# Three small f32 products of an attention and routing stage: two or four array tiles side by side, against one after another

## The chip, the cores and the metric

The kernel runs on one core of one Trainium2 chip. The metric is the device time of one execution in microseconds; lower is better. Three runs of the kernel before gave 1607.35, 1610.32 and 1610.68 us; the median is 1610.32 us. One execution, the one of 1610.68 us, was also recorded by the profiler: its span, from the first to the last recorded instruction, is 1608.6 us.

## The reference

The program is one gated block with four stages, on x of 16 sequences of 256 tokens and 512 features. The change touches the first stage and the routing of the second:

```python
x = x + jnp.tanh(g_xattn[0]) * _L0_xattn_ref(_layernorm(x, axis=-1), ctx_1024, ...)   # strided attention, 16 heads
x = x + jnp.tanh(g_ffn[0]) * _L0_ffn_ref(_layernorm(x, axis=-1), controller, f1, f2, bias)
x = x + jnp.tanh(g_xattn[1]) * _L1_xattn_ref(_layernorm(x, axis=-1), ctx_1024, ctx_1024, mask)
x = x + jnp.tanh(g_ffn[1]) * _L1_ffn_ref(_layernorm(x, axis=-1), ln_g, ln_b, w1, w2)  # int8 / ternary, quantiles

# in _L0_xattn_ref: a query sees itself, and every key whose index (or whose own index) is a multiple of 32
allowed = (i[:, None] == i[None, :]) | (jnp.minimum(i[:, None], i[None, :]) % stride == 0)
# in _L0_ffn_ref: 16 tokens form a group; each of 64 slots (16 experts x 4) takes the token with the largest logit
logits = jnp.einsum('...btd,des->...btes', grouped, controller)
logits = logits + tie
perm = (logits == jnp.max(logits, axis=-3, keepdims=True)).astype(x.dtype)
```

## The kernel before

The program is a row of phases, each closed by a barrier over all engines. The change lies in `phase1` alone. It computes the first attention for all 16 sequences, and for each the second layer norm, the routing table `perm` (which token each of the 64 slots takes) and a three-way bf16 split of the normalised rows (`parts`, written to `xparts` in memory for the next phase).

Phase 1 is a software pipeline written out by hand: `step(b, par, F, M, T, L)` issues the work of three sequences in one go. F is the front of sequence b (transposes of context and normalised x, the K, V and Q projections), M the middle of sequence b-1 (scores, softmax, attention output, output projection, `x1`), T the tail of sequence b-2 (layer norm, transposes `x2T`, routing logits, `perm`). `schedule` peels the first two steps (b = 0 with F only, b = 1 with F and M), runs steps 2 to 15 with F, M and T, and ends with b = 16 (M and T) and b = 17 (T only). Every engine has its own copy of the step as a list of instructions in program order; waits on semaphores join them. A sequence has NT = 2 tiles of P = 128 tokens and C = 4 chunks of 128 features.

What the change and the prediction speak of, all in the step:

- **O** (TensorE, line 439): the attention over the 8 strided keys, for all 16 heads at once. Its contraction runs over 128 rows, 16 heads x 8 keys, against `vbd`, a matrix that is zero outside the 32 columns of a row's own head. Rows 0 to 63 (heads 0 to 7) have values only in columns 0 to 255, rows 64 to 127 only in 256 to 511. The kernel before uses that: four products of 64 rows and 256 columns, `u` choosing the half of the rows and the half of the columns, in banks `bO[:, u]`.
- **R** (line 448): the output of the queries at multiples of 32, summed over two key tiles t; one product for each of the four chunks c puts 32 output rows at partitions 32c. The loop has t outside and c inside.
- **S** (line 459): the routing logits, summed over four chunks c. The product has 64 output rows (slots); tile t of the tokens lies at partitions 64t, so the logits of a sequence are a square of 128 partitions (t, slot) and 128 tokens.
- VectorE adds the tie break (`lt`, line 755), takes the maximum in groups of 16 tokens (`gm`, line 758) and compares (`pmT`, line 760); TensorE turns `pmT` by one bf16 transpose (line 326, `turn`), and ScalarE copies the result to `perm` (line 579).
- VectorE adds the queries' own share to O (`attn`, line 750, after one wait for O). TensorE turns `oR` and `attn` (line 326), ScalarE and VectorE split the turned tiles in high and low parts (`atT`, lines 505 and 646), VectorE puts the strided queries' rows in (lines 764 to 774) and signals `atT_global`, and TensorE projects them (`rows_of("o", ...)`, line 342, tiles `Wo` and `atT`).
- SP writes `parts` to memory when POOL's last subtraction (line 626) is done, and POOL waits for O before it may overwrite `vbd`.

The large products of the step (`three`, line 342) run in f32r, O, R and S in f32. PSUM's eight banks are all taken: T0, T1, M0, M1, S, R and two for O.

Of the kernel before, what the change touches and what calls it, by code (L numbers as in the profile page):

```python
# [22 lines left out]
P = 128  # L23
# [107 lines left out]
def shape_constants():  # L131

    p = np.arange(P)
    g8 = np.arange(G)
    h16 = np.arange(H)
    f = np.float32
    tok = np.arange(NT)[None, :] * P + p[:, None]
    return {
        "c_ident": np.eye(P, dtype=f),

        "c_headmask": np.repeat((p[:, None] // DK == np.arange(HC)[None]).astype(f), G, axis=1),

        "c_gmask": np.where(STRIDE * g8[None, None, :] < tok[:, :, None], 0, NEG).astype(f).reshape(P, NT * G),
        "c_rowmask": (p[:, None] % STRIDE != 0).astype(f),

        "c_vmask": (np.arange(D)[None, :] // DK == p[:, None] // G).astype(f),

        "c_rmask": np.where((np.arange(S)[None, :] >= STRIDE * (p[:, None] % G)) | (np.arange(S)[None, :] % STRIDE == 0), 0, NEG).astype(f),
        "c_tie": np.tile(np.linspace(0.0, 1e-06, NE, dtype=f), (P, GR)),
        "c_bits": np.tile((1 << np.arange(30, -1, -1)).astype(np.int32), (P, 1)),  # L150
        "c_quads": np.tile(np.array(radix_four(), dtype=np.int64).astype(np.uint32).view(np.int32).reshape(1, -1), (P, 1)),
        "c_ibits": np.tile((1 << np.arange(16, -1, -1)).astype(f), (P, 1)),
        "c_groupmask": (p[:, None] // NE == np.arange(GR)[None]).astype(f),
    }


def phase1(nc, x, ctx, gx, Wq, bq, Wk, bk, Wv, bv, Wo, bo, ctrl, K, x_mid, xparts, perm, groupmask, vg_d):
# [5 lines left out]
    with ExitStack() as es:  # L163
# [6 lines left out]
        rowmask = sbt("rowmask", [P, 1])  # L170
        vmask = sbt("vmask", [P, D])
        rmask = sbt("rmask", [P, S])
        tie = sbt("tie", [P, P])
        ctrl_s = sbt("ctrl", [P, C, SL])
        bqT, bkT = sbt("bqT", [P, C]), sbt("bkT", [P, C])
        bvb, tgbo = sbt("bvb", [P, D]), sbt("tgbo", [P, D])
# [49 lines left out]
        flat = lambda a: (a if len(a.shape) == 3 else a[:, :, :]).rearrange("p h g -> p (h g)")  # L226
        part = lambda k: parts[:, :, :, k, :].rearrange("p c t k -> p t c k")
        x2c, r1c = [a[:, :, :].rearrange("p t (c k) -> p t c k", c=C) for a in (x2, r1)]
        lt, gm = sbt("lt", [P, P]), sbt("gm", [P, GR])
        pmT = sbt("pmT", [P, P], BF16)  # L230

        ps = lambda n: es.enter_context(nc.psum_tensor("p1_" + n, [P, 512], F32))
        bT0, bT1, bM0, bM1, bS, bR = [ps(n) for n in ("T0", "T1", "M0", "M1", "S", "R")]
        bO = es.enter_context(nc.psum_tensor("p1_O", [P, 2, NT, D // 2], F32))
        bT, bM = (bT0, bT1), (bM0, bM1)

        names = """x_in0 x_in1 c_in0 c_in1 dve_step var1 rstd1 norm1 xb_done T_full ctx_high xn_high at_high
            ctxT xnT x2T pT atT atT_global perm_done gmask_in M_full kT_done qT_done V_done x1_done qk_ready
# [83 lines left out]
        def _(pe):  # L322
# [39 lines left out]
            def step(b, par, F, M, T, L):  # L362
# [66 lines left out]
                if M:  # L429
                    if n.named("pT"):  # L430
                        pe.wait_ge(*n.mark("pT"))
                    pe.wait_ge(s["vbd_done"], n.next(s["vbd_done"]))
                    for t in range(NT):
                        if n.named(f"O{t}"):
                            pe.wait_ge(*n.mark(f"O{t}"))
                    for t in range(NT):
                        for u in range(2):
                            heads, cols = slice(u * P // 2, (u + 1) * P // 2), slice(u * D // 2, (u + 1) * D // 2)
                            mm = pe.matmul(bO[:, u, t, :], pT[heads, t, :], vbd[heads, cols], start=True, stop=True)
                    mm.then_inc(s["O_full"], 1)  # L440
                    for t in range(NT):
                        n.expect(f"O{t}", s["attn_done"])

                    if n.named("R"):
                        pe.wait_ge(*n.mark("R"))
                    for t in range(NT):
                        for c in range(C):
                            mm = pe.matmul(bR[c * HC * G:(c + 1) * HC * G, 0:P], pT[:, 2 + t, c * HC * G:(c + 1) * HC * G],
                                           V[1 - par][:, t, c * P:(c + 1) * P], start=(t == 0), stop=(t == NT - 1))
                    mm.then_inc(s["R_full"], 1)  # L450
                    n.expect("R", s["oR_done"])
                if T:
                    if n.named("x2T"):
                        pe.wait_ge(*n.mark("x2T"))
                    if n.named("S"):
                        pe.wait_ge(*n.mark("S"))
                    for c in range(C):
                        for t in range(NT):
                            mm = pe.matmul(bS[t * SL:(t + 1) * SL, 0:P], ctrl_s[:, c, :], x2T[:, c, t * P:(t + 1) * P], start=(c == 0), stop=(c == C - 1))
                    mm.then_inc(s["logits_full"], 1)  # L460
                    n.expect("S", s["logits_taken"])
                if F:
# [18 lines left out]
                if T:  # L481
                    if n.named("T1"):
                        pe.wait_ge(*n.mark("T1"))
                    pe.wait_ge(s["pmT_done"], n.next(s["pmT_done"]))
                    n.apart()
                    permb = bT1[:, 0:NT * SL // 2].bitcast(BF16)
                    turn(permb[:, :], pmT[:, :], identb).then_inc(s["T_full"], 1)
                    n.expect("T1", s["perm_done"])
                if M:
                    pe.wait_ge(s["atT_global"], n.next(s["atT_global"]))  # L490
# [95 lines left out]
        @block.gpsimd  # L586
        def _(pool):
            n = Count(pool)

            def rstd(out, var, ready, done):  # L590
                pool.wait_ge(s[ready], n.next(s[ready]))
                pool.tensor_tensor(out[:, :], var[:, :], mhalf[:, :], ALU.pow).then_inc(s[done], 1)  # L592

            def step(b, par, F, M, T, L):
                if isinstance(b, int) and b == 0:
                    pool.wait_ge(s["tgbo_done"], 1)
                if F:

                    pool.wait_ge(s[f"x_in{par}"], n.next(s[f"x_in{par}"], 16))
                    if (used := n.reuse(s["x1_done"], 2, NT)) is not None:  # L600
                        pool.wait_ge(s["x1_done"], used)
                    pool.tensor_tensor(xb[par][:, :, :], xin[par][:, :, :],  # L602
                                       tgbo[:, :].rearrange("p (a d) -> p a d", a=1).broadcast_to([P, NT, D]), ALU.add).then_inc(s["xb_done"], 1)
                if T:
                    rstd(rs2, ve2, "var2", "rstd2")
                if M:

                    pool.wait_ge(s["p_ready"], n.next(s["p_ready"]))
                    pool.tensor_tensor(vself[:, :, :].rearrange("p t (h k) -> p (t h) k", h=H),
                                       V[1 - par][:, :, :].rearrange("p t (h k) -> p (t h) k", h=H),  # L610
                                       pself[:, :].rearrange("p (h a) -> p h a", a=1).broadcast_to([P, NT * H, DK]), ALU.mult).then_inc(s["vself_done"], 1)
                if L:
                    rstd(rs, ve, "var1", "rstd1")
                if T:
                    pool.wait_ge(s["b0_done"], n.next(s["b0_done"]))
                    pool.tensor_tensor(r1c, x2c, part(0), ALU.subtract).then_inc(s["r1_done"], 1)
                if M:
                    pool.wait_ge(s["O_full"], n.next(s["O_full"]))
                if F:
                    pool.wait_ge(s["vrep_in"], n.next(s["vrep_in"], 16))  # L620
                    pool.tensor_tensor(vbd[:, :], vrep[:, :], vmask[:, :], ALU.mult).then_inc(s["vbd_done"], 1)
                if M:
                    pool.wait_ge(s["atT_global"], n.next(s["atT_global"]))
                if T:
                    pool.wait_ge(s["b1_done"], n.next(s["b1_done"]))
                    pool.tensor_tensor(part(2), r1c, part(1), ALU.subtract).then_inc(s["b2_done"], 1)

            schedule(n, lambda b, par: rstd(rs, ve, "var1", "rstd1"), step)

        @block.vector  # L630
        def _(dve):
# [44 lines left out]
            def step(b, par, F, M, T, L):  # L676
# [68 lines left out]
                    normalise(xn, xin[1 - par], mv, rs, "rstd1", "norm1")  # L745
                if M:
                    dve.wait_ge(s["vself_done"], n.next(s["vself_done"]))
                    dve.wait_ge(s["O_full"], n.next(s["O_full"]))
                    for t in range(NT):
                        dve.tensor_tensor(attn[:, t, :].rearrange("p (u d) -> p u d", u=2), bO[:, :, t, :],  # L750
                                          vself[:, t, :].rearrange("p (u d) -> p u d", u=2), ALU.add).then_inc(s["attn_done"], 1)
                if T:

                    dve.wait_ge(s["logits_full"], n.next(s["logits_full"]))
                    dve.tensor_tensor(lt[:, :], bS[:, 0:P], tie[:, :], ALU.add).then_inc(s["logits_taken"], 1)
                    dve.wait_ge(s["logits_taken"], n.next(s["logits_taken"]))
                    groups = lambda a: a[:, :].rearrange("e (g k) -> e g k", k=NE)
                    dve.tensor_reduce(gm[:, :], groups(lt), AX.X, ALU.max).then_inc(own, 1)
# [1699 lines left out]
```

## Time and profile before

| | us |
|---|---|
| median of 3 runs | 1610.32 |
| the profiled execution | 1610.68 |
| its span | 1608.6 |
| TensorE busy | 1304.2 (81%) |
| VectorE busy | 1027.0 (64%) |
| ScalarE busy | 759.1 (47%) |
| GpSimd busy | 433.5 (27%) |
| phase 1, from the start to the barrier | about 0 to 566 |

The page cuts the span in 40 slices of 40.2 us; a digit is the share of a slice in which an engine was busy. Phase 1 is slices 1 to 14. A record on TensorE has a start that was observed and an end that is modelled, and records overlap: what an instruction costs there is the distance between starts. One f32 product leaves two records on TensorE and two weight loads, an f32r or bf16 product one. So the 128 products S of the trace stand as x256.

### The profile page before, as it was taken

The numbers are of one execution on the slowest core, as the hardware profiler recorded it, in microseconds if no ns is written. First come the engines' busy times: TensorE is split into PE (matmuls) and PEld (weight loads), VectorE is DVE, ScalarE is ACT, GpSimd is POOL, SyncE is SP. The second block draws the span as 40 slices with busy tenths as digits, with TensorE's granted clock in tenths as the row PEclk, the third lists the DMA queues.
The fourth block names the chain that finished last, engine by engine and source line by source line (L and its number), as shares of the span: only waits on it lengthen the run. The fifth ranks groups of instructions, "written<-read, shape, count | busy, mean of one in ns | idle before, by whom it ended". The sixth has DMA issues, their size and how long they took to land. (4 is left out here: it accounts for less than half of the span.)

```text
span 1608.6 us, 25261 instructions
## 1 busy us (share of the span) xinstructions
PE 1304.2 (81%) x9084; PEld 935.0 (58%) x9106; DVE 1027.0 (64%) x2374; ACT 759.1 (47%) x1145; POOL 433.5 (27%) x435
## 2 busy tenths in 40 slices
PE   6999999999999559999958999995142799244996
PEld 5788888888888347666425666664132444142442
DVE  5677667767776434444325787877396488776774
ACT  3233343434333214564323555553473555486991
POOL 1233333333333201110014878775100000000021
PEclk9999999999999769999979999997555799655998
DMA  6122231223121196885699888841300277322974
GB/s 219 45 71 73 87 105 66 73 85 105 66 73 62 49 338 223 295 314 223 249 289 275 241 229 241 229 145 40 109 1 3 111 307 305 142 79 69 419 298 157
DMA packets 100471, 261.81 MB, mean 163 GB/s; under 512 B 11120, under 2 KB 22544, under 8 KB 93200
## 3 DMA queue, kind: packets, MB, share of 16 engines
q1 hardware_dynamic: 88704, 226.82, 40.6%
q0 software_dynamic: 8688, 32.51, 6.2%
q10 hardware_dynamic: 2976, 1.14, 0.3%
q8 instruction: 60, 0.98, 0.3%
q14 instruction: 43, 0.35, 0.1%
HBM read 155.32 MB, written 105.12 MB: 162 GB/s over the span
## 5 line engine op out<-in xcount | busy, mean ns | idle before, releaser
L1203 PE MATMUL p_s<-p_rows,p_permT 128*128 128x512 f32 x256 | 132.2, 614 | 6.1 <-DMA p_rows<-inter_d 4.0
L922 PEld LDWEIGHTS p_sel<-p_pick,p_xp 128*128 128x128 bf16 x1536 | 91.4, 101 | 57.2 <-issue 32.6
L922 PE MATMUL p_sel<-p_pick,p_xp 128*128 128x128 bf16 x1536 | 102.5, 226 | 23.8 <-DVE p_pick L1044 12.5
L2267 POOL DMA_DIRECT2D p_y<-residual x8 | 10.8, 1347 | 404.8 <-POOLq L113 343.2
L1934 PE MATMUL p_z<-qT,w1T 128*128 128x512 bf16 x501 | 112.6, 385 | 3.0 <-PEq L113 2.5
L1060 DVE COPY p_selT<-p_sel 128x512 f32<-128x512 f32 x64 | 44.3, 692 | 104.6 <-PE p_sel L922 104.6
L2291 PE MATMUL p_o<-w2T,p_Gq 128*128 128x512 bf16 x376 | 85.2, 384 | 8.8 <-DVE p_Gq L2348 8.5
L1993 DVE MAX8 cand<-hid 128x8 f32<-128x128 f32 x384 | 74.7, 277 | 25.2 <-ACT hid L1981 25.2
L1934 PEld LDWEIGHTS p_z<-qT,w1T 128*128 128x128 bf16 x512 | 50.6, 99 | 64.7 <-issue 5.9
L1005 ACT ACTIVATE p_selT<-p_sel 128x512 f32<-128x512 f32 x64 | 38.2, 597 | 91.4 <-PE p_sel L922 91.4
L342 PE MATMUL p_M<-p_ctxTh,p_Wkh 128*128 128x256 f32 x256 | 76.0, 297 | 1.9 <-DVE p_Wkl L668 1.9
L342 PE MATMUL p_M<-p_xnTh,p_Wqh 128*128 128x256 f32 x256 | 75.0, 293 | 1.0 <-DVE p_V L741 1.0
L342 PE MATMUL p_M<-p_ctxTh,p_Wkl 128*128 128x256 f32 x256 | 73.2, 286 | 0.0
L342 PE MATMUL p_M<-p_ctxTl,p_Wkh 128*128 128x256 f32 x256 | 73.1, 286 | 0.0
L342 PE MATMUL p_M<-p_xnTh,p_Wql 128*128 128x256 f32 x256 | 72.0, 281 | 0.0
L342 PE MATMUL p_M<-p_xnTl,p_Wqh 128*128 128x256 f32 x256 | 71.9, 281 | 0.0
L2291 PEld LDWEIGHTS p_o<-w2T,p_Gq 128*128 128x128 bf16 x384 | 37.9, 99 | 54.8 <-DVE p_Gq L2348 8.6
L512 ACT ACTIVATE p_qT<-p_M,p_bqT 128x256 f32<-128x256 f32 x64 | 26.9, 470 | 84.1 <-PE p_M L342 84.1
L602 POOL TENSOR_TENSOR p_xb<-p_xin,p_tgbo 128x1024 f32<-128x1024 f32 x16 | 39.1, 2444 | 92.2 <-DVE p_sharedk L792 75.0
L592 POOL TENSOR_TENSOR p_rs<-p_ve,p_mhalf 128x2 f32<-128x2 f32 x32 | 22.3, 697 | 153.3 <-DVE p_ve L658 153.2
L1758 PE MATMUL q_tot<-q_cnt,q_ones 128*128 128x4 f32 x32 | 9.2, 359 | 67.0 <-DVE q_junk L1808 37.8
L1981 ACT ACTIVATE hid<-p_z,zs 128x2048 f32<-128x2048 f32 x24 | 47.2, 1967 | 33.0 <-PE p_z L1934 32.8
(335 smaller groups left out, 3910.2 us busy)
## 6 DMA issues: line engine op xcount, KB each, us to landing
inter_d<-p_stage SPq DMA_DIRECT2D x64, 512.0 KB, 4.0
p_rows<-inter_d SPq DMA_DIRECT2D x128, 256.0 KB, 5.3
activations<-hid SPq DMA_DIRECT2D x24, 1024.0 KB, 3.9
p_cin<-in_ctx_dram SPq DMA_DIRECT2D x32, 512.0 KB, 5.3
xparts<-p_parts SPq DMA_DIRECT2D x16, 768.0 KB, 3.2
hid<-activations SPq DMA_DIRECT2D x10, 1024.0 KB, 9.6
p_xp<-xparts SPq DMA_DIRECT2D x3, 3072.0 KB, 25.3
p_xin<-in_x_dram SPq DMA_DIRECT2D x16, 512.0 KB, 4.3
```

What stands on the lines that cost most here:

```text
L342: mm = pe.matmul(out, left[a][:, c, lcols], right[e][:, c, rcols], start=(k == 0), stop=(k == len(terms) - 1))
L512: a = act.activation(dst[:, c, :], bM[k][:, (c % 2) * S:(c % 2 + 1) * S], ACT.Identity, bias=bias[:, c:c + 1])
L592: pool.tensor_tensor(out[:, :], var[:, :], mhalf[:, :], ALU.pow).then_inc(s[done], 1)
L602: pool.tensor_tensor(xb[par][:, :, :], xin[par][:, :, :], tgbo[:, :].rearrange("p (a d) -> p a d", a=1).broadcast_to([P, NT, D]), ALU.add) ...
L922: mm = pe.matmul(bsel[u % 2][:, k * P:(k + 1) * P], xp[:, c, tile, r, :], pick[sb % 2][:, tile, :, :].rearrange("p s g -> p (s g)"), start ...
L1005: act.activation(*picked(q, u), ACT.Copy).then_inc(s["sel_act"], 1)
L1060: dve.tensor_copy(*picked(q, u)).then_inc(s["sel_dve"], 1)
L1203: mm = pe.matmul(bo[t][:, :], permT[b % 2][:, t, k, :], R[b % 2][:, t, k, :], start=(k == 0), stop=(k == NK - 1))
L1934: mm = pe.matmul(bank, w1T[:, c, fc * P:(fc + 1) * P], qT[:, c, bass.ds(first, TB)], start=(c == 0), stop=(c == C - 1))
L1981: act.activation(Gs[j % R][:, h * QUAD:(h + 1) * QUAD, :], bz[n % 2][:, :, :], ACT.Gelu, scale=zs[:, 0:1]).then_inc(s["gelu_done"], 1)
L1993: a = dve.max(cand[:, c:c + 8], Gs[j % R][:, :, k * OCT:(k + 1) * OCT])
L2291: mm = pe.matmul(bo[i % 2][t][:, :], Gq[n % QR][:, k, t * P:(t + 1) * P], w2T[:, h * QUAD + k, :], start=(h == 0 and k == 0), stop=(h == N ...
```

## The change

Four edits, all in phase 1. O becomes one product per token tile with the full 128 rows and 512 columns, each in a bank of its own with its own signal; VectorE waits per tile, GpSimd for both. R's two loops change places, c outside and t inside. S becomes one product of 64 slots and 256 tokens per chunk, so that `lt`, `gm`, `pmT` and the tie table are 64 partitions by 256 instead of 128 by 128, and `pmT` is turned by two transposes of 64 rows. The result is the same in all of them.

```diff
-        "c_tie": np.tile(np.linspace(0.0, 1e-06, NE, dtype=f), (P, GR)),
+        "c_tie": np.tile(np.linspace(0.0, 1e-06, NE, dtype=f), (SL, S // NE)),
...
-        lt, gm = sbt("lt", [P, P]), sbt("gm", [P, GR])
-        pmT = sbt("pmT", [P, P], BF16)
+        lt, gm = sbt("lt", [SL, S]), sbt("gm", [SL, S // NE])
+        pmT = sbt("pmT", [SL, S], BF16)
...
-        bO = es.enter_context(nc.psum_tensor("p1_O", [P, 2, NT, D // 2], F32))
+        bT0, bT1, bM0, bM1, bS, bR, bO0, bO1 = [ps(n) for n in ("T0", "T1", "M0", "M1", "S", "R", "O0", "O1")]
...
-                    for t in range(NT):
-                        for u in range(2):
-                            heads, cols = slice(u * P // 2, (u + 1) * P // 2), slice(u * D // 2, (u + 1) * D // 2)
-                            mm = pe.matmul(bO[:, u, t, :], pT[heads, t, :], vbd[heads, cols], start=True, stop=True)
-                    mm.then_inc(s["O_full"], 1)
-                    for t in range(NT):
+                        pe.matmul(bO[t][:, :], pT[:, t, :], vbd[:, :], start=True, stop=True).then_inc(s["O_full"], 1)
                         n.expect(f"O{t}", s["attn_done"])
...
-                    for t in range(NT):
-                        for c in range(C):
+                    for c in range(C):
+                        for t in range(NT):
                             mm = pe.matmul(bR[c * HC * G:(c + 1) * HC * G, 0:P], pT[:, 2 + t, c * HC * G:(c + 1) * HC * G],
                                            V[1 - par][:, t, c * P:(c + 1) * P], start=(t == 0), stop=(t == NT - 1))
...
                     for c in range(C):
-                        for t in range(NT):
-                            mm = pe.matmul(bS[t * SL:(t + 1) * SL, 0:P], ctrl_s[:, c, :], x2T[:, c, t * P:(t + 1) * P], start=(c == 0), stop=(c == C - 1))
+                        mm = pe.matmul(bS[0:SL, 0:S], ctrl_s[:, c, :], x2T[:, c, :], start=(c == 0), stop=(c == C - 1))
...
-                    turn(permb[:, :], pmT[:, :], identb).then_inc(s["T_full"], 1)
+                    for t in range(NT):
+                        mm = turn(permb[:, t * SL:(t + 1) * SL], pmT[:, t * P:(t + 1) * P], identb)
+                    mm.then_inc(s["T_full"], 1)
...
-                    dve.wait_ge(s["O_full"], n.next(s["O_full"]))
                     for t in range(NT):
-                        dve.tensor_tensor(attn[:, t, :].rearrange("p (u d) -> p u d", u=2), bO[:, :, t, :],
-                                          vself[:, t, :].rearrange("p (u d) -> p u d", u=2), ALU.add).then_inc(s["attn_done"], 1)
+                        dve.wait_ge(s["O_full"], n.next(s["O_full"]))
+                        dve.tensor_tensor(attn[:, t, :], bO[t][:, :], vself[:, t, :], ALU.add).then_inc(s["attn_done"], 1)
```

TensorE's program in a step of the loop, from the turn of `x2` to the Q projection. In the kernel before (`p1_sharedv` is x2, `p1_sharedo` on the right of O holds pT, left of S it holds x2T; the shape is output rows by columns):

```order
L326 MATMUL p1_T1<-p1_ident,p1_sharedv 128x128 [waits p1_pT]
L326 MATMUL p1_T1<-p1_ident,p1_sharedv 128x128 x3
L439 MATMUL p1_O<-p1_vbd,p1_sharedo 128x256 [waits p1_attn_done,p1_vbd_done,p1_pT]
L439 MATMUL p1_O<-p1_vbd,p1_sharedo 128x256 x3
L448 MATMUL p1_R<-p1_V1,p1_sharedo 32x128 [waits p1_sR_taken]
L448 MATMUL p1_R<-p1_V1,p1_sharedo 32x128 x7
L459 MATMUL p1_S<-p1_sharedo,p1_ctrl 64x128 [waits p1_sT_done,p1_x2T]
L459 MATMUL p1_S<-p1_sharedo,p1_ctrl 64x128 x7
L342 MATMUL p1_M0<-p1_xnTh,p1_Wqh 128x256 [waits p1_V_done,p1_xnT]
```

The same place in the changed kernel:

```order
L325 MATMUL p1_T1<-p1_ident,p1_sharedv 128x128 [waits p1_pT]
L325 MATMUL p1_T1<-p1_ident,p1_sharedv 128x128 x3
L435 MATMUL p1_O0<-p1_vbd,p1_sharedo 128x512 [waits p1_attn_done,p1_vbd_done,p1_pT]
L435 MATMUL p1_O1<-p1_vbd,p1_sharedo 128x512 [waits p1_attn_done]
L442 MATMUL p1_R<-p1_V1,p1_sharedo 32x128 [waits p1_sR_taken]
L442 MATMUL p1_R<-p1_V1,p1_sharedo 32x128 x7
L452 MATMUL p1_S<-p1_sharedo,p1_ctrl 64x256 [waits p1_sT_done,p1_x2T]
L452 MATMUL p1_S<-p1_sharedo,p1_ctrl 64x256 x3
L341 MATMUL p1_M0<-p1_xnTh,p1_Wqh 128x256 [waits p1_V_done,p1_xnT]
```

Nothing changed places among the three groups; O went from four products to two, S from eight to four, each twice as wide. R's eight read alike in this view; which chunk and which t each is, the diff shows.

TensorE's program at the end of the same step, where `pmT` is turned, in the kernel before:

```order
L342 MATMUL p1_M1<-p1_xnTh,p1_Wql 128x256
L326 MATMUL p1_T1<-p1_identb,p1_pmT 128x128 [waits p1_atT,p1_pmT_done]
L342 MATMUL p1_M0<-p1_Woh,p1_atTh 128x512 [waits p1_qT_done,p1_atT_global]
L342 MATMUL p1_M0<-p1_Wol,p1_atTh 128x512
L342 MATMUL p1_M0<-p1_Woh,p1_atTl 128x512
```

And in the changed kernel:

```order
L341 MATMUL p1_M1<-p1_xnTh,p1_Wql 128x256
L325 MATMUL p1_T1<-p1_identb,p1_pmT 128x64 [waits p1_atT,p1_pmT_done]
L325 MATMUL p1_T1<-p1_identb,p1_pmT 128x64
L341 MATMUL p1_M0<-p1_Woh,p1_atTh 128x512 [waits p1_qT_done,p1_atT_global]
L341 MATMUL p1_M0<-p1_Wol,p1_atTh 128x512
```

One transpose became two, between the same neighbours; the order of the other engines' instructions is as it was.

## Rows read from the trace of the kernel before

**Rows 1.** The page: TensorE's busy share in 40 slices, and its granted clock.

```profile
PE   6999999999999559999958999995142799244996
PEclk9999999999999769999979999997555799655998
```

**Rows 2.** Busy time by stretch; the first line names the columns.

```profile
core 0: us, PE busy (x) PEld busy (x) DVE busy (x) ACT busy (x) POOL busy (x), PEclk, DMA share, GB/s
45.00:90.00 45.00, 44.89 (x332) 38.60 (x325) 29.22 (x67) 13.89 (x32) 9.15 (x6) 0.98 0.14 43
...
90.00:325.00 235.00, 233.97 (x1857) 201.54 (x1856) 168.01 (x368) 90.80 (x187) 88.78 (x53) 1.00 0.23 80
```

**Rows 3.** TensorE's waits in 100 to 560 us: total, times, longest.

```profile
PE p_T L326 <- DVE p_sharedv L663: 6.0, 2, 4.7
```

**Rows 4.** TensorE in time, one step: start, us, engine, line, names, rows*columns of array.

```profile
313.47 0.38 PE L326 MATMUL p_T<-p_ident,p_sharedv 128*128 128x128 f32 x2
313.78 1.13 PE L439 MATMUL p_O<-p_vbd,p_sharedo 64*128 64x256 f32 x8
314.84 0.64 PE L448 MATMUL p_R<-p_V,p_sharedo 128*32 128x128 f32 x16
315.42 1.09 PE L459 MATMUL p_S<-p_sharedo,p_ctrl 128*64 128x128 f32 x16
316.44 0.39 PE L342 MATMUL p_M<-p_xnTh,p_Wqh 128*128 128x256 f32 x1
...
319.39 0.27 PE L326 MATMUL p_T<-p_ident,p_oR 128*128 128x128 f32 x1
...
323.52 0.23 PE L326 MATMUL p_T<-p_identb,p_pmT 128*128 128x128 bf16 x1
323.56 0.47 PE L342 MATMUL p_M<-p_Woh,p_atTh 128*128 128x512 f32 x1
```

**Rows 5.** The same, cut to 314.80 to 314.87: R records that had begun.

```profile
314.84 0.32 PE L448 MATMUL p_R<-p_V,p_sharedo 128*32 128x128 f32 x4
```

**Rows 6.** The same, cut to 314.87 to 315.00.

```profile
314.84 0.43 PE L448 MATMUL p_R<-p_V,p_sharedo 128*32 128x128 f32 x8
```

**Rows 7.** TensorE in time in a later phase: one f32 product, then transposes.

```profile
901.16 1.02 PE L1203 MATMUL p_s<-p_rows,p_permT 128*128 128x512 f32 x2
902.02 1.04 PE L1219 MATMUL p_T<-p_ident,p_xn 128*128 128x128 f32 x8
```

**Rows 8.** VectorE by group, 100 to 560 us: busy, mean ns, idle before.

```profile
L705 DVE TENSOR_TENSOR p_s<-p_T,p_gmask 128x256 f32<-128x256 f32 x14 | 5.9, 424 | 23.6 <-PE p_T L326 23.6
...
L758 DVE TENSOR_REDUCE p_gm<-p_lt 128x8 f32<-128x128 f32 x15 | 4.3, 286 | 0.5
L755 DVE TENSOR_TENSOR p_lt<-p_S,p_tie 128x128 f32<-128x128 f32 x15 | 4.2, 282 | 5.2 <-PE p_S L459 5.2
```

**Rows 9.** VectorE in time, the same step.

```profile
317.77 0.40 DVE L760 TENSOR_TENSOR p_pmT<-p_lt,p_gm 128x128 bf16<-128x128 f32 x1
319.77 0.29 DVE L764 TENSOR_TENSOR p_aRm<-p_T,p_headmask 128x128 f32<-128x128 f32 x1 [1.60 <-PE p_T L326]
...
322.58 0.22 DVE L774 TENSOR_TENSOR p_atTl<-p_aR,p_atTh 128x32 fp32r<-128x32 f32 x1
```

**Rows 10.** TensorE in time, steps 16 and 17.

```profile
533.16 1.91 PE L439 MATMUL p_O<-p_vbd,p_sharedo 64*128 64x256 f32 x8
535.00 0.64 PE L448 MATMUL p_R<-p_V,p_sharedo 128*32 128x128 f32 x16
...
555.31 1.97 PE L459 MATMUL p_S<-p_sharedo,p_ctrl 128*64 128x128 f32 x16 [0.69 <-ACT p_sharedo L557]
```

**Rows 11.** ScalarE in time: the last copy to `perm`.

```profile
559.40 0.26 ACT L579 ACTIVATE perm<-p_T 128x128 bf16<-128x128 bf16 x1
```

**Rows 12.** SP's queue in time: the last write of phase 1, the first read of phase 2.

```profile
561.78 0.34 SPq L310 DMA_DIRECT2D xparts<-p_parts  x1
566.65 2.40 SPq L871 DMA_DIRECT2D p_xp<-xparts  x4
```

More of the change, by code:

```diff
@@ L172, in phase1 @@
         rmask = sbt("rmask", [P, S])
-        tie = sbt("tie", [P, P])
+        tie = sbt("tie", [SL, S])
         ctrl_s = sbt("ctrl", [P, C, SL])
@@ L228, in phase1 @@
         x2c, r1c = [a[:, :, :].rearrange("p t (c k) -> p t c k", c=C) for a in (x2, r1)]
-        lt, gm = sbt("lt", [P, P]), sbt("gm", [P, GR])
-        pmT = sbt("pmT", [P, P], BF16)
+        lt, gm = sbt("lt", [SL, S]), sbt("gm", [SL, S // NE])
+        pmT = sbt("pmT", [SL, S], BF16)
         ps = lambda n: es.enter_context(nc.psum_tensor("p1_" + n, [P, 512], F32))
-        bT0, bT1, bM0, bM1, bS, bR = [ps(n) for n in ("T0", "T1", "M0", "M1", "S", "R")]
-        bO = es.enter_context(nc.psum_tensor("p1_O", [P, 2, NT, D // 2], F32))
-        bT, bM = (bT0, bT1), (bM0, bM1)
+        bT0, bT1, bM0, bM1, bS, bR, bO0, bO1 = [ps(n) for n in ("T0", "T1", "M0", "M1", "S", "R", "O0", "O1")]
+        bT, bM, bO = (bT0, bT1), (bM0, bM1), (bO0, bO1)
         names = """x_in0 x_in1 c_in0 c_in1 dve_step var1 rstd1 norm1 xb_done T_full ctx_high xn_high at_high
@@ L617, in step @@
                 if M:
-                    pool.wait_ge(s["O_full"], n.next(s["O_full"]))
+                    pool.wait_ge(s["O_full"], n.next(s["O_full"], NT))
                 if F:
@@ L747, in step @@
                     dve.wait_ge(s["vself_done"], n.next(s["vself_done"]))
-                    dve.wait_ge(s["O_full"], n.next(s["O_full"]))
                     for t in range(NT):
-                        dve.tensor_tensor(attn[:, t, :].rearrange("p (u d) -> p u d", u=2), bO[:, :, t, :],
-                                          vself[:, t, :].rearrange("p (u d) -> p u d", u=2), ALU.add).then_inc(s["attn_done"], 1)
+                        dve.wait_ge(s["O_full"], n.next(s["O_full"]))
+                        dve.tensor_tensor(attn[:, t, :], bO[t][:, :], vself[:, t, :], ALU.add).then_inc(s["attn_done"], 1)
                 if T:
                     dve.wait_ge(s["logits_full"], n.next(s["logits_full"]))
-                    dve.tensor_tensor(lt[:, :], bS[:, 0:P], tie[:, :], ALU.add).then_inc(s["logits_taken"], 1)
+                    dve.tensor_tensor(lt[:, :], bS[0:SL, 0:S], tie[:, :], ALU.add).then_inc(s["logits_taken"], 1)
                     dve.wait_ge(s["logits_taken"], n.next(s["logits_taken"]))
```

## The prediction

> **What bounds the kernel now.** I read the page's 40 slices first: TensorE is busy in nine tenths or more of slices 2 to 13, where phase 1 runs, at the full granted clock of 2.4 GHz [rows 1]. The stretches say how full: from 90 to 325 us it is busy 233.97 of 235.00 us, while VectorE has 168.01, ScalarE 90.80, GpSimd 88.78 [rows 2]. A busy TensorE could still be one with modelled ends, so I looked at its waits: from 100 to 560 us the largest is 6.0 us in all, in two pieces, one of 4.7, for a rest of some 450 us [rows 3]. The loop of steps 2 to 15 is therefore bound by TensorE's own stream: what is added to it is added to the time, 14 times over. All three products of the change stand in that stream.
>
> **What the array does now with O, R and S.** First the price of one pass. A full-array f32 product of 512 columns in a later phase has two records, and the next group starts 902.02 - 901.16 = 0.86 us after it [rows 7]: 0.43 us a pass, 0.84 ns a column, so 0.215 us for 256 columns and 0.108 for 128. Now the stretch from O to the projection [rows 4]:
>
> - O, 8 records of 256 columns on 64 rows: one after another they would take 8 x 0.215 = 1.72 us; it took 314.84 - 313.78 = 1.06.
> - R, 16 records of 128 columns on 32 array columns: 16 x 0.108 = 1.73; it took 0.58.
> - S, 16 records on 64 array columns: 1.73; it took 1.02.
>
> So records of different parts of the array run side by side: O in 4 rounds of 0.215 (0.86 + 0.20 for filling and changing over), R in 4 rounds of 0.108 (0.43 + 0.15), S in 8 rounds (0.86 + 0.16). Narrow cuts show it directly: four R records stand by 314.87, eight by 315.00 [rows 5, 6], which is one round of four, then the next round 0.13 later.
>
> **The change, part by part, for one step of the loop.**
>
> O: 2 products of 512 columns on all 128 rows, 2 passes each, nothing beside them: 4 x 0.43 = 1.72 us. The multiply-adds on the zero half of `vbd` are now done. O needs no change of array shape after the transposes, which also fill 128 x 128, so I drop the 0.10 us between the last transpose (its pass starts some 0.11 after 313.47 and takes 0.11) and 313.78, and keep 0.09 for the change to R. From 313.68 to R: 1.16 before, 1.81 after, **+0.65**. Bounds: +0.55 (no change-over left) to +0.90 (0.20 of overhead and the 0.10 stay).
>
> R: the same 8 products. Before, four neighbours in the program are four different column strips. After, neighbours are the two t of one strip and accumulate in the same place. If TensorE starts products in program order, the second waits for the first, and only it and the first of the next strip can share: turns c0t0 | c0t1, c1t0 | c1t1, c2t0 | c2t1, c3t0 | c3t1, that is 5 turns of two passes, 10 rounds of 0.108 instead of 4: **+0.65**. Bounds: 0 (a held product holds nothing behind it, all four strips run on their own, 4 rounds) and +0.97 (13 rounds, if only single passes overlap: 4 for c0, 3 more for each further strip). The rows show the first passes of all four strips before any second pass [rows 5, 6], so a product's second pass does not hold its neighbour back; whether a held product does, no row shows. I take the middle one, since it needs only starts in order.
>
> The Trainium skill is on both sides here. "TensorE: Matmul & The Clock Gate", Part 3, states that matmuls start and end in strict program order; by that R takes the 5 turns, +0.65. "TensorEngine Tiling (Array Packing)", Key Properties, states that tiles operate independently, and by that taken literally R costs nothing; this is a rival below.
>
> S: 4 products of 256 columns on 64 array columns, alone: 8 passes of 0.215 = 1.72 + 0.16 = 1.88 against 1.02: **+0.86** (0.75 if part of the overhead goes, 0.95 if some is added).
>
> Turn of `pmT`: one bf16 transpose now costs 0.04 us in the stream (323.52 to 323.56, [rows 4]). A second one adds 0.04. Both have 64 rows, so the array changes shape before and after, twice some 0.10: **+0.25**, with bounds 0.04 and 0.50.
>
> VectorE: `lt` goes from 282 to about 424 ns and `gm` from 286 to about the same, as the 128x256 operation of line 705 takes 424 [rows 8]; `pmT` 0.40 to perhaps 0.6 (0.54 to 0.8). Together +0.5 us a step on VectorE. It is covered: after `pmT` VectorE is idle 1.60 us before it gets the turned `oR` [rows 9], and TensorE reaches that turn at 319.39, behind S and a 2.95 us projection, all of which moves later along with S. If the cover were gone it would be 14 x 0.5 = 7 us. `atT_global` is ready at 322.58 + 0.22 = 322.80 and TensorE asks for it at 323.56 [rows 4, 9]; the chain to it starts at TensorE's turns, so this 0.76 us keeps its size. The new waits per tile on VectorE come earlier than the one they replace for tile 0, and for tile 1 at 313.68 + 1.72 + some 0.3, about 315.7; two adds later `attn` is there, well ahead of TensorE, which turns it behind `oR`, at 319.39 [rows 4] and then 2.2 later. Behind GpSimd's wait for O only `vbd` is queued, which is needed a step later: nothing. SP has no changed instruction.
>
> Sum for a step: 0.65 + 0.65 + 0.86 + 0.25 = 2.41 us.
>
> **The steps outside the loop.** Step 1 has O and R, not S; TensorE is full there too, 44.89 of 45.00 us [rows 2]: +1.3. Step 16 has all, but waits of other engines in between; O runs partly at the lower clock (1.84 us from 533.16 to 535.00 instead of 1.06 [rows 10]). The path goes from O through R, S and then VectorE's three operations to `atT_global`. With TensorE's 2.1 and VectorE's 0.5, and the turn of `pmT` hidden behind `atT_global`: +2.5 (2 to 3.5). Step 17 has S at the 1.2 GHz level (1.97 us [rows 10]), so +1.7 there, +0.5 on VectorE and +0.2 for the turn. That goes into `perm`, complete at 559.40 + 0.26 = 559.66 [rows 11]; it would be ready by about 562. But phase 1 ends with the write of `parts`, issued at 561.78, and phase 2 reads only at 566.65 [rows 12]. Nothing of it reaches the end: 0.
>
> **Sum:** 14 x 2.41 + 1.3 + 2.5 = 33.7 + 3.8 = 37.5 us. The profiled execution is 1610.68 us with a span of 1608.6, so 2.1 lie around it, unchanged: 1648.2. The median shown is 0.36 below that run, and I predict 1610.3 + 37.5 = **1647.8 us**, a ratio of 1.023. The later phases have the same instructions and start from a barrier.
>
> **Rivals.**
>
> 1. *R's strips run on their own.* For it: no row has a first pass waiting behind another strip's second pass [rows 5, 6]. Against: no row has a held product with others behind it either. R costs nothing in 16 steps (14, and steps 1 and 16): 16 x 0.65 = 10.4 less, 1637.4 us.
> 2. *R is worse, 13 rounds.* 16 x 0.32 = 5.2 more, 1653.0 us.
> 3. *Full width runs at one column a cycle.* The slower f32 pace could belong to array parts alone. Then O has 4 passes of half of 0.43, 0.86 + 0.09 = 0.95 against 1.16 (-0.21), S has 8 of 0.108 + 0.16 = 1.02 as before (0). With R at its bound of 0 and the turn at its bound of 0.04 that is -0.17 a step, 14 x -0.17 = -2.4 us, about 1608, not slower. It decides from the pass price: below 0.25 us for 512 columns. Against it: the full-width product of [rows 7], 0.43 a pass.
> 4. *TensorE is not what ends the step*, and a wait somewhere takes up the 2.4 us: then near 1610 to 1615. Against it: 1.03 us idle in 235 [rows 2]; spread over the seven steps in that stretch, less than 0.15 us a step is there to take up.
> 5. *VectorE's longer chain becomes the wait* before `atT_global` or the turn of `attn`: up to 7 us more, 1655. Against: the idle 1.60 us [rows 9].
>
> **How the numbers follow.** Forecast 0.60, with its own range 1643 to 1652 from the bounds of O, S and the turn (the turn alone is -3 to +3.5, O -1.4 to +3.5, S -1.5 to +1.3, step 16 another 1). Rival 1 0.24, rival 2 0.07, rival 3 0.02, rival 4 0.04, rival 5 0.03. The range reaches from rival 1 with its terms at the low side to rival 2 with its own at the middle: 1632 to 1656. About 0.2% (3.2 us) is what a measurement of this kernel can tell from no change. All but rivals 3 and 4 are far above it: slower 0.95, same 0.03, faster 0.02.
>
> **What the profile of the changed kernel would show.** O as x4 records of 128*128 and 512 columns, R's start 1.8 us after the last transpose; R's start to S's about 1.24 us (0.58 if rival 1 holds, 1.55 if rival 2), and in narrow cuts records in ones and twos, not fours; S's start to the projection 1.9 us; so each edit shows by itself, whatever the total. Two bf16 transposes and 0.3 us to the projection of `Wo`. TensorE as full as before in the loop, VectorE's wait before line 764 still there, phase 1 longer by some 37 us and every later phase as long as before. I am wrong if TensorE's idle time in the loop grows by more than a few us, if O's passes are shorter than 0.4 us, or if later phases carry a difference of more than 3 us.

## The result, and the profile after

The changed kernel is slower: 1634.88 us median (1632.84 to 1636.59) against 1608.89 (1607.35 to 1610.68) for the kernel before in the same runs. The ratio is 1.0165, 95% interval 1.0150 to 1.0179, so +24 to +29 us. The forecast was 1647.8, +37.5 us. The stated range, 1632 to 1656, holds the time, but the forecast's own range, 1643 to 1652, does not: rival 1, which had 1637.4, is the case that came about.

The page of the changed kernel: TensorE's share and clock in 40 slices of 40.8 us. TensorE is full from slice 2 to 13 as before, at the full clock [rows 1].

```profile
PE   6999999999999738999957999996141799343996
PEclk9999999999999968999978999998555699755998
```

The changed kernel by stretch (columns as in rows 2):

```profile
90.00:325.00 235.00, 234.24 (x1672) 192.64 (x1671) 160.63 (x350) 84.75 (x175) 82.26 (x49) 1.00 0.23 79
```

TensorE has 0.76 us without work in 235, before it had 1.03 [rows 2]; it does fewer and longer things. VectorE's busy time in the stretch fell from 168.01 to 160.63 us, because fewer steps fit in it. So the loop is still bound by TensorE's own stream.

TensorE in time in the changed kernel, the same place in a step as rows 4:

```profile
326.71 1.88 PE L435 MATMUL p_O<-p_vbd,p_sharedo 128*128 128x512 f32 x4
328.52 0.67 PE L442 MATMUL p_R<-p_V,p_sharedo 128*32 128x128 f32 x16
329.12 1.94 PE L452 MATMUL p_S<-p_sharedo,p_ctrl 128*64 128x256 f32 x8
...
330.99 0.39 PE L341 MATMUL p_M<-p_xnTh,p_Wqh 128*128 128x256 f32 x1
...
338.16 0.23 PE L325 MATMUL p_T<-p_identb,p_pmT 64*128 64x64 bf16 x2
338.32 0.50 PE L341 MATMUL p_M<-p_Woh,p_atTh 128*128 128x512 f32 x1
```

From start to start:

| | before [rows 4] | forecast | after |
|---|---|---|---|
| O to R | 1.06 (1.16 with the gap before it) | 1.81 | 1.81, no gap |
| R to S | 0.58 | 1.24 | **0.60** |
| S to the projection | 1.02 | 1.88 | 1.87 |
| turns of `pmT` to the projection | 0.04 | 0.29 with the gap before it | 0.16, and 0.09 more gap before it |
| one step, O to the next O | 31.90 | 34.31 | 33.66 |

The steps are regular: O starts at 91.08 us in step 2 and at 528.68 in step 15, 13 steps of 33.66 on average; before, 90.25 and 505.22, 13 steps of 31.92. The difference of a step is 1.74 to 1.76 us. The forecast's terms without R make 0.65 + 0.86 + 0.25 = 1.76.

### The profile page after: what moved, and what is told of

The parts are those of the page before. It is cut to its first block and busy times, and to the rows that moved or that the text cites. A ratio compares the mean times of both kernels' runs of the same rounds, so it can differ in the third digit from the quotient of the medians.

```text
span 1630.0 us, 24926 instructions
## 1 busy us (share of the span) xinstructions
PE 1327.1 (81%) x8930; PEld 934.2 (57%) x8930; DVE 1032.4 (63%) x2374; ACT 759.7 (47%) x1145; POOL 432.6 (27%) x435
```

## The experiments

All are edits of one of the two kernels and ran beside the kernel before on the same chip. Ratios are to the kernel before, with 95% intervals. "Period" is the mean distance in us between the starts of O in neighbouring steps of the profiled execution, from step 2 to step 15; it is 31.92 in the kernel before, where single steps lie between 31.89 and 32.07.

| run | ratio | median us | period |
|---|---|---|---|
| R's loops exchanged, alone | 1.0000 (0.9991 to 1.0010) | 1608.69 | 31.93 |
| O alone | 1.0063 (1.0046 to 1.0079) | 1620.66 | 32.57 |
| S and its shapes alone | 1.0109 (1.0092 to 1.0126) | 1626.16 | 32.98 |
| changed kernel, R as before | 1.0158 (1.0140 to 1.0177) | 1634.33 | 33.64 |
| S tile by tile | 1.0057 (1.0038 to 1.0076) | 1616.01 | 32.40 |
| O half by half | 0.9993 (0.9983 to 1.0003) | 1606.64 | 31.92 |
| S by twos | 1.0003 (0.9991 to 1.0014) | 1609.32 | 31.97 |
| S by threes | 1.0029 (1.0017 to 1.0041) | 1613.54 | 32.18 |
| O on four strips, behind S | 1.0018 (1.0007 to 1.0030) | 1610.59 | 31.83 |
| O on four strips, in its place | 0.9962 (0.9948 to 0.9975) | 1603.71 | 31.61 |

### R's order costs nothing

```diff
-                    for t in range(NT):
-                        for c in range(C):
+                    for c in range(C):
+                        for t in range(NT):
                             mm = pe.matmul(bR[c * HC * G:(c + 1) * HC * G, 0:P], ...
```

> The kernel before with R's two loops exchanged (chunk outside, token tile inside) and nothing else. Theory A (a product held back because its own column strip is busy holds nothing behind it): R's start to S's start stays at 0.58 to 0.62 us, the kernel at 1609 us, within 0.2%. Theory B (products start in program order, the prediction's middle value): 1.24 us for R, 16 x 0.65 = +10.4 us, 1619. Theory C (only single passes overlap): 1.55 us, +15.6 us.

The kernel with this edit alone is as fast as before, and R takes nearly the same time (315.95 - 315.35 = 0.60 us, before 0.58; theory B had 1.24):

```profile
315.35 0.66 PE L448 MATMUL p_R<-p_V,p_sharedo 128*32 128x128 f32 x16
315.95 1.09 PE L459 MATMUL p_S<-p_sharedo,p_ctrl 128*64 128x128 f32 x16
```

The reverse, R put back in the changed kernel:

> The changed kernel with R's loops as they were before. Theory A: R was free, so this is the changed kernel's time, +26 us over before, 1635, within 0.2%. A variant of B in which R cost something that another wait then hid would show 1625 to 1633.

It measured 1.0158, the changed kernel 1.0165; the intervals overlap almost wholly, and the period is 33.64 against 33.66. Theory A holds on both sides. How it happens shows in narrow cuts of the changed kernel's R, from 328.53 to 328.60, 328.60 to 328.69 and 328.69 to 328.75 us:

```profile
328.52 0.34 PE L442 MATMUL p_R<-p_V,p_sharedo 128*32 128x128 f32 x4
...
328.52 0.43 PE L442 MATMUL p_R<-p_V,p_sharedo 128*32 128x128 f32 x7
...
328.52 0.45 PE L442 MATMUL p_R<-p_V,p_sharedo 128*32 128x128 f32 x8
```

Four passes are under way 0.08 us after the first began. Where four passes in a row are known to be of one part, as in the run "S tile by tile" below, their starts spread over 0.38 us, about 0.11 apart. The records do not name the strip, but four starts within 0.08 us can only be the first passes of four strips. In the program, though, the second product is of the first strip again. It is held, and the products behind it go ahead. "TensorEngine Tiling (Array Packing)", Key Properties, of the Trainium skill, says that tiles run independently, and here that is what the trace shows. "TensorE: Matmul & The Clock Gate", Part 3, of the Trainium skill, has matmuls start in strict program order; between products of different strips the measurement says otherwise, since that order would make R 1.24 us long, and it is 0.60.

### O and S, each alone

```diff
 # O alone
-                            mm = pe.matmul(bO[:, u, t, :], pT[heads, t, :], vbd[heads, cols], start=True, stop=True)
+                        pe.matmul(bO[t][:, :], pT[:, t, :], vbd[:, :], start=True, stop=True).then_inc(s["O_full"], 1)
 # S alone, with tie, lt, gm, pmT at 64 x 256 and two turns
-                            mm = pe.matmul(bS[t * SL:(t + 1) * SL, 0:P], ctrl_s[:, c, :], x2T[:, c, t * P:(t + 1) * P], ...)
+                        mm = pe.matmul(bS[0:SL, 0:S], ctrl_s[:, c, :], x2T[:, c, :], start=(c == 0), stop=(c == C - 1))
```

> The kernel before with O alone as two full-width products in banks of their own. If O costs what its passes say, the time from the last transpose to R grows from 1.16 to 1.81 us, +0.65 a step, 16 steps: +10 us, 1619. If the loss of the 26 us were elsewhere (the clock, the later phases) O alone would show 0 to 3.

> The kernel before with S alone as four products of 256 columns, with the 64 x 256 shape of logits, maxima and table and the two transposes. By the passes +0.86 a step for S and, in the full change, about +0.25 for the turn: 14 x 1.1 in the loop plus 1.0 to 1.5 in step 16, +16 to 17 us, 1625 to 1626. With a turn that costs nothing more, +13. A rival in which VectorE's longer chain counts as well: +23.

O alone gives +0.63% (+7 to +13 us, 10 at the centre), S with all that hangs on it +1.09% (+15 to +20, 17.5 at the centre). TensorE in time in one step, first with O alone, then with S alone:

```profile
319.52 1.88 PE L435 MATMUL p_O<-p_vbd,p_sharedo 128*128 128x512 f32 x4
321.34 0.65 PE L442 MATMUL p_R<-p_V,p_sharedo 128*32 128x128 f32 x16
321.91 1.09 PE L453 MATMUL p_S<-p_sharedo,p_ctrl 128*64 128x128 f32 x16
```

```profile
322.96 0.65 PE L448 MATMUL p_R<-p_V,p_sharedo 128*32 128x128 f32 x16
323.54 1.94 PE L458 MATMUL p_S<-p_sharedo,p_ctrl 128*64 128x256 f32 x8
325.40 0.39 PE L342 MATMUL p_M<-p_xnTh,p_Wqh 128*128 128x256 f32 x1
```

O takes 1.82 us and S 1.86; in the changed kernel they take 1.81 and 1.87. The periods grow by 0.64 and 1.06 us against 0.65 and 1.11 forecast. Together they are 1.72% and 1.70 us, the full change is 1.65% and 1.74 us: the two parts add up and leave at most 0.04 us a step for R. S at 1.06 x 14 is 14.8 us; the rival of VectorE's longer chain (+23) falls.

### How much may be held

Two products in a row for one part cost next to nothing. S has four for each half of the array, so it can be made to hold more:

```diff
-                    for c in range(C):
-                        for t in range(NT):
+                    for t in range(NT):
+                        for c in range(C):
                             mm = pe.matmul(bS[t * SL:(t + 1) * SL, 0:P], ctrl_s[:, c, :], x2T[:, c, t * P:(t + 1) * P], ...)
```

> The kernel before with S's loops exchanged: the four products of token tile 0 (array columns 0 to 63), then the four of tile 1 (columns 64 to 127). Theory A with a deep queue per part: both halves run side by side as before, S's start to the projection stays at 1.02 us, time 1609. Theory A with a shallow queue: the first product of tile 1 starts only when some of tile 0's are done, S between 1.1 and 1.8 us, 0 to +13 us. Theory B (in order): 7 of 8 products alone, 14 rounds of 0.108 instead of 8, +0.65 a step, +10 us.

The ratio is +0.57%, +6 to +12 us, which alone would fit theory B (+10) as well as theory A with a shallow queue (0 to +13). The period decides: it grew by 0.48 us, not 0.65. S took 351.54 - 350.02 = 1.52 us instead of 1.02, within the 1.1 to 1.8 of the shallow queue. Its first part in the trace, cut at 350.00 to 350.45 and at 350.00 to 350.60, and then its end:

```profile
350.02 0.65 PE L459 MATMUL p_S<-p_sharedo,p_ctrl 128*64 128x128 f32 x4
...
350.02 0.82 PE L459 MATMUL p_S<-p_sharedo,p_ctrl 128*64 128x128 f32 x6
...
351.54 0.39 PE L342 MATMUL p_M<-p_xnTh,p_Wqh 128*128 128x256 f32 x1
```

By 350.45 four passes had begun, one after another: two products of tile 0, alone. By 350.60 it is six, which is two in the time of one: tile 1 has started, with tile 0's third product. Then both halves run together until tile 0 is done, and tile 1 finishes alone, as much later as it began later (0.5 us). My reading: behind a running product one more can be held for the same part of the array; a second one stops the stream until the first held one runs. That is theory D of the next two runs, which could have refuted it. One store of held products that all parts share does not fit: here two held products of one part already stop the stream, while in R of the changed kernel three are held, one each of three strips, when the fourth strip starts.

```diff
-                    for c in range(C):
-                        for t in range(NT):
+                    for t, c in [(0, 0), (0, 1), (0, 2), (1, 0), (1, 1), (1, 2), (0, 3), (1, 3)]:
```

> S's eight products in the order tile 0 chunks 0 1 2, tile 1 chunks 0 1 2, then chunk 3 of each. Theory D: the third product of tile 0 stops the stream until the second one runs, so tile 1's first product starts one product (two passes, 0.27 us with the filling) after tile 0's: S 1.02 + 0.25 = about 1.27 us, period 32.15, +4 us, 1612 to 1613. A deep queue would show 1.02; tile by tile, where two products had to go ahead, showed 1.51.

> S's eight products in the order tile 0 chunks 0 1, tile 1 chunks 0 1, tile 0 chunks 2 3, tile 1 chunks 2 3. Theory D, from the exchange of S's loops: behind a running product one more may be held for the same part of the array without stopping what follows, a second held one stops the stream. Here no more than that stands ahead of the other half at any point that matters: S stays at 1.02 us, period 31.90, time 1609. Theory E (what counts is how many neighbours in the program share a part, whatever is held): half of what tile by tile cost, +0.25 us a step, 1612 to 1613.

By threes, S took 350.21 - 348.91 = 1.30 us (theory D: 1.27), the period is 32.18 (32.15), the ratio 1.0029 (+3 to +7 us). By twos it took 348.75 - 347.67 = 1.08 and the period is 31.97; the difference in time is too small to measure. S by threes:

```profile
348.91 1.36 PE L459 MATMUL p_S<-p_sharedo,p_ctrl 128*64 128x128 f32 x16
350.21 0.39 PE L342 MATMUL p_M<-p_xnTh,p_Wqh 128*128 128x256 f32 x1
```

And by twos:

```profile
347.67 1.15 PE L459 MATMUL p_S<-p_sharedo,p_ctrl 128*64 128x128 f32 x16
348.75 0.39 PE L342 MATMUL p_M<-p_xnTh,p_Wqh 128*128 128x256 f32 x1
```

Theory E would have put twos at 1.27; it falls. So an order may put two of these products of one part in a row, not three. Twos exceed the old 1.02 by 0.05 us. In the trace's single records this lies at one place: in one half of the array a pass that starts at 348.18 is followed by the next at 348.33, 0.15 us later, where all but the first pass of each half are followed after 0.11. The other half begins its third product at 348.16. By theory D only then can the fourth product of that half leave the stream, and behind it the third product of the first-named half, just as that half falls free; it would then start like the first product of a group, whose second pass comes 0.16 us after its first. That fits, but no run tests it.

For row halves instead of column strips:

```diff
-                    for t in range(NT):
-                        for u in range(2):
+                    for u in range(2):
+                        for t in range(NT):
                             heads, cols = ...
```

> The kernel before with O's loops exchanged: both token tiles of rows 0 to 63, then both of rows 64 to 127. Does what holds for column strips hold for row halves? Theory A: 1.06 us from O to R as before, time 1609. Theory B: three turns of two passes of 0.215 instead of two, +0.43 a step, +7 us, 1616.

O took 346.63 - 345.56 = 1.07 us (1.06 before; theory B had 0.43 more) and the ratio is 0.9993 (0.9983 to 1.0003): two in a row are free for row halves too.

```profile
345.56 1.14 PE L439 MATMUL p_O<-p_vbd,p_sharedo 64*128 64x256 f32 x8
346.63 0.64 PE L448 MATMUL p_R<-p_V,p_sharedo 128*32 128x128 f32 x16
```

### Further the other way: O on four strips

If rounds are the price, `vbd` offers more than two halves: rows 32u to 32u+31 have values only in columns 128u to 128u+127. Each strip was given a bank of its own, as each half had before. O has only two banks, so the other two strips use the upper halves of R's and S's.

```diff
+        bank4 = lambda u: (bO[0][:, 0:S], bO[1][:, 0:S], bR[:, S:2 * S], bS[:, S:2 * S])[u]
...
-                        for u in range(2):
-                            heads, cols = slice(u * P // 2, (u + 1) * P // 2), slice(u * D // 2, (u + 1) * D // 2)
-                            mm = pe.matmul(bO[:, u, t, :], pT[heads, t, :], vbd[heads, cols], start=True, stop=True)
+                        for u in range(C):
+                            heads, cols = slice(u * HC * G, (u + 1) * HC * G), slice(u * P, (u + 1) * P)
+                            mm = pe.matmul(bank4(u)[:, t * P:(t + 1) * P], pT[heads, t, :], vbd[heads, cols], start=True, stop=True)
```

> The kernel before, taken further the other way: O as eight products of 32 rows and 128 columns, four row strips side by side, each strip in a bank of its own (the two O banks, the upper halves of R's and S's), which puts O behind S and makes four adds of 256 columns out of VectorE's two of 512. If the price of O is its rounds: 4 rounds of 0.108 instead of 4 of 0.215, -0.43 us a step, about -6.5 us, 1602. If the start-up of the array and the waits on R's and S's banks weigh as much, no change, 1609; if VectorE's longer and later adds reach the turn of attn, slower than before.

A miss: 1.0018, a little slower. In this version O stands behind R and S. TensorE in time, in one step:

```profile
311.34 1.03 PE L327 MATMUL p_T<-p_ident,p_sharedv 128*128 128x128 f32 x8
312.30 0.64 PE L437 MATMUL p_R<-p_V,p_sharedo 128*32 128x128 f32 x16
313.16 1.09 PE L450 MATMUL p_S<-p_sharedo,p_ctrl 128*64 128x128 f32 x16 [0.21 <-issue]
314.22 0.38 PE L462 MATMUL p_O<-p_vbd,p_sharedo 32*128 32x128 f32 x2
```

O itself did what was expected, 314.88 - 314.22 = 0.66 us instead of 1.06. But R to S is 0.86 instead of 0.58. S needs `x2T`, ScalarE's copy of the transposes just ahead; the copy ends at 313.05, 0.11 us before S starts, and O had been the work that covered it. The period fell by 0.09 instead of 0.4, and in step 16, where there is no projection to cover VectorE's later adds, TensorE waited 1.36 us for them. So the version was made again with O in its old place, VectorE's third add (in R's bank) behind ScalarE's copy of R, its fourth (in S's bank) behind S:

> O on four row strips as in the earlier run (eight products of 32 rows and 128 columns in four banks), but left at its old place ahead of R and S, with VectorE's third add behind the copy of R and its fourth behind S. In the earlier run O took 0.66 instead of 1.06 us but S then waited about 0.28 us for the turned x2, and the period fell only from 31.90 to 31.82. Here O keeps its gain and S does not wait: period 31.47, -0.4 x 14 = -6 us, 1603. If VectorE's adds now hold up the turn of attn or of oR: period 31.9 or more, 1609 or slower.

1603.71 us, ratio 0.9962 (0.9948 to 0.9975): this beats both kernels, by 4 to 8 us against the kernel before. TensorE in time in this kernel; O's first round is four records, two in the banks named O, one in R's and one in S's:

```profile
342.21 0.38 PE L442 MATMUL p_O<-p_vbd,p_sharedo 32*128 32x128 f32 x2
342.23 0.37 PE L442 MATMUL p_R<-p_vbd,p_sharedo 32*128 32x128 f32 x1
342.23 0.37 PE L442 MATMUL p_S<-p_vbd,p_sharedo 32*128 32x128 f32 x1
...
342.87 0.65 PE L451 MATMUL p_R<-p_V,p_sharedo 128*32 128x128 f32 x16
343.44 1.09 PE L462 MATMUL p_S<-p_sharedo,p_ctrl 128*64 128x128 f32 x16
344.47 0.39 PE L343 MATMUL p_M<-p_xnTh,p_Wqh 128*128 128x256 f32 x1
```

O to R is 0.66 us, R to S 0.57, S to the projection 1.03. Most steps take 31.5 us, as was expected, but two take 32.2, so the mean is 31.61, and the last steps lose some of the gain: in the profile phase 2's first read comes only 3.2 us earlier (563.41 against 566.65). The rest of the 4 to 8 us is not traced to a place.

## Why the prediction was right, and where it was wrong

**What bounds the loop**: right. TensorE has no more idle time than before, and the parts add up. None of the loop's time was taken up elsewhere, so rival 4 falls.

**Rounds, not records**: right. The 0.43 us of a full 512-column pass, read from a product in a later phase [rows 7], gave O 1.81 us and S 1.88; measured were 1.81 and 1.87. Rival 3 falls with them.

**R**: this step failed. The prediction charged +0.65 us a step, because it needed "only starts in order", and that was an assumption which rows 5 and 6 did not bear out. They were as good an argument for rival 1. R takes 0.60 us in the new order. The wrong term was 16 x 0.65 = 10.4 us, nearly all of the 11.5 by which the forecast of +37.5 exceeds the +26.0 of the medians. The runs showed what stands in its place: one product held for each part of the array, and the stream goes on. The range was right only because it reached down to rival 1; the case on which the forecast stood, with a chance of 0.60, did not come about.

**The turn of `pmT`**: +0.25 forecast. From the start of the last record ahead (337.95 us) to the projection of `Wo` at 338.32 is 0.37; before, the same records lie at about 323.40 and 323.56, 0.16. That is +0.21, at the size of the term.

**VectorE's longer operations**: right that they are covered. Its timeline in the changed kernel:

```profile
331.10 0.42 DVE L749 TENSOR_TENSOR p_lt<-p_S,p_tie 64x256 f32<-64x256 f32 x1 [0.88 <-PE p_S L452]
331.55 0.41 DVE L752 TENSOR_REDUCE p_gm<-p_lt 64x16 f32<-64x256 f32 x1
331.99 0.42 DVE L754 TENSOR_TENSOR p_pmT<-p_lt,p_gm 64x256 bf16<-64x256 f32 x1
334.32 0.29 DVE L758 TENSOR_TENSOR p_aRm<-p_T,p_headmask 128x128 f32<-128x128 f32 x1 [1.91 <-PE p_T L325]
```

`lt` 0.42 and `gm` 0.41 as forecast, `pmT` 0.42 instead of 0.6. The starting point was misread: the 0.40 of rows 9 is not the comparison's own price. Here are two steps of the kernel before, each with the subtraction of GpSimd nearest to it. The first subtraction was still running when the comparison began, and ended at 318.03; the second had ended at 537.02:

```profile
315.56 2.47 POOL L616 TENSOR_TENSOR p_sharedv<-p_sharedv,p_parts 128x1024 f32<-128x1024 f32 x1 [0.98 <-ACT p_parts L562]
317.77 0.40 DVE L760 TENSOR_TENSOR p_pmT<-p_lt,p_gm 128x128 bf16<-128x128 f32 x1
...
534.89 2.13 POOL L616 TENSOR_TENSOR p_sharedv<-p_sharedv,p_parts 128x1024 f32<-128x1024 f32 x1 [3.97 <-ACT p_parts L562]
537.36 0.29 DVE L760 TENSOR_TENSOR p_pmT<-p_lt,p_gm 128x128 bf16<-128x128 f32 x1
```

In 14 of the 16 sequences the subtraction was still running when the comparison began, and the comparison ended 0.15 us after it; in the other two it took 0.29 us, like `lt` and `gm`. In the changed kernel it starts after the subtraction's end and takes 0.42, as `lt` does, in 15 of 16. The traces do not show why it ends with the subtraction, and no run tests it. The idle time before line 758 (764 before) grew from 1.60 to 1.91 us.

**Step 16**: right in kind, wrong in sum. It was to cost 2.5 us, of which R 0.65. `Wo`'s first product moved from 540.60 to 567.46, 1.70 more than O's start in that step (533.16 to 558.32, +25.16), so 1.7 against 1.85 without R. But then 1.6 us came back, which the prediction had not seen. The stretches from that product on, of the kernel before, of the changed one, and of the changed one with R as before:

```profile
540.50:550.00 9.50, 7.41 (x24) 5.60 (x24) 2.71 (x5) 0.00 (x0) 2.15 (x1) 0.82 0.22 91
```

```profile
567.30:576.00 8.70, 5.85 (x24) 4.45 (x24) 3.28 (x8) 0.00 (x0) 2.15 (x1) 1.00 0.32 131
```

```profile
566.50:578.00 11.50, 8.39 (x24) 6.35 (x24) 3.29 (x8) 0.00 (x0) 2.30 (x2) 0.75 0.27 108
```

The 24 products are the same. In the kernel before, the granted clock averages 0.82 there, so part of them ran at the 1.2 GHz level, and from the first start to the last they took 7.01 us; in the changed kernel it is 1.00, all at 2.4 GHz, and 5.45 us. The third line speaks for luck and against a gain of the change: that kernel differs from the changed one only in R's order, and its 24 products took 7.99 us. Its phase 2 first read at 593.70, 27.05 us later than in the kernel before, against 25.31 for the changed kernel. In the stretch ahead TensorE was busy 6.95 of 10.50 us at a mean granted clock of 0.77 in the kernel before, and 8.32 of 12.30 at 0.82 in the changed one. Why the clock then fell in the one and not in the other stays open.

**Step 17**: hidden, as forecast. The changed kernel's SP queue:

```profile
587.08 0.34 SPq L309 DMA_DIRECT2D xparts<-p_parts  x1
591.96 2.40 SPq L865 DMA_DIRECT2D p_xp<-xparts  x4
```

ScalarE's last copy to `perm` began at 587.67, later than the write of `parts` was issued, where before it was 2.4 us earlier [rows 11, 12]; the distance from that write to phase 2's first read is 4.88 us, as 4.87 before. So S took 3.7 us instead of 2.0 in step 17, at the 1.2 GHz level both times, and none of the difference reached the end. But less cover is left than was forecast: the copy came 3.0 us later against the write, not 2.4. The comparison is what the prediction had too small there, 2.04 us instead of 0.57; part of that was made up again between the turn and ScalarE's copy, 0.30 us apart instead of 0.75. It again ran beside a subtraction of GpSimd and ended after it:

```profile
584.87 2.12 POOL L621 TENSOR_TENSOR p_parts<-p_sharedv,p_parts 128x1024 bf16<-128x1024 f32 x1 [1.17 <-ACT p_parts L569]
585.22 2.04 DVE L754 TENSOR_TENSOR p_pmT<-p_lt,p_gm 64x256 bf16<-64x256 f32 x1
```

**The sum.** Phase 2's first read moved from 566.65 to 591.96: +25.3 us, which is 0.8 up to step 2's O, 13 x 1.74 = 22.6 from there to step 15's, 1.7 to step 16's and 0.1 for the rest (1.7 up to `Wo`, of which 1.6 came back). Of the 0.8, step 1 has 0.67, where 0.65 was forecast without R. The medians differ by 26.0. The two profiled executions differ by only 21.4 in their spans (1630.0 and 1608.6): from phase 2 on they differ by 3.9 us. The prediction had named more than 3 us there as a sign that it was wrong. It turned up and means nothing here: from phase 2's first read to the end the twelve profiled executions take 1037.2 to 1042.3 us with the same instructions, and the lowest value is that of the kernel with R's loops exchanged, whose time is that of the kernel before. So later phases have to be compared over runs, not in one profile each.

## What to carry to other kernels

Where small products lie on different parts of TensorE's array, their cost is rounds: count how many passes a part has to do, with the widest overlap the shapes allow, and compare start-to-start distances, not busy times. Making such products "fuller" by multiplying zeros or by using one part for both tiles undoes the sharing: here it cost 1.7 us of a step of 32. Going to more, smaller parts paid here only when the banks for it were found without moving the work away from what it covered. An exchange of loops around these f32 products was free, or nearly so, as long as no more than two in a row were for the same part.

## What the runs showed of the hardware that was not expected

- A product whose part of the array is busy does not stop the products behind it: in the changed kernel first passes of four strips are under way within 0.08 us although every second product in the program is for a busy strip.
- At most one such product is held for a part, as far as these f32 products of two passes show: for passes of 0.108 us four in a row cost 0.48 us a step, three in a row 0.26, two in a row 0.00 to 0.05.
- A change between shapes of array parts cost about 0.09 us: in the changed kernel O's last pass starts at 328.00 and lasts 0.43, and R starts at 328.52. O behind the transposes, which fill the array as it does, had no such gap.
- The comparison on VectorE with bf16 output takes 0.29 us for 128 x 128 and 0.42 for 64 x 256 when no subtraction of GpSimd runs beside it. Where one did, it ended 0.15 to 0.28 us after the subtraction's end, however long that made it (0.40 to 0.64 us in the kernel before, 2.04 in the changed one).
